# Two small copies per attention head, from VectorE to ScalarE

## The diff under test

`ksub` and `qsub`, the copies of sampled keys and queries at the head of the chain, are issued on ScalarE's queue and count on its semaphore. Everything after them is as it was.

```diff
         def emit_mhat_chain(h):
             hb = h % 2
             st.chain_toks[hb] = {}
-            tok_ksub = P.do("vector", (lambda v, h=h, hb=hb: v.tensor_copy(
+            tok_ksub = P.do("scalar", (lambda s, h=h, hb=hb: s.copy(
                 ksub[hb][:, :], ksub_src(h))),
-                waits=kv_ready + [st.prev_stats[hb]], inc="ve")
-            tok_qsub = P.do("vector", (lambda v, hb=hb: v.tensor_copy(
+                waits=kv_ready + [st.prev_stats[hb]], inc="ac")
+            tok_qsub = P.do("scalar", (lambda s, hb=hb: s.copy(
                 qsub[hb][:, :], qh[hb][:, 0:S:16])),
-                waits=[tok_qh[hb], st.prev_stats[hb]], inc="ve")
+                waits=[tok_qh[hb], st.prev_stats[hb]], inc="ac")
             tok_stats = P.do("tensor", (lambda t, hb=hb: t.matmul(
                 st_ps[:, 0:S // SUB], qsub[hb][:, :], ksub[hb][:, :], start=True, stop=True)),
                 waits=[tok_ksub, tok_qsub, st.tok_stats_red, st.tok_bcast_copy, P.tok("ac")],
```

## The program it belongs to

```python
# per core: x is (2048, 2048); 16 heads of 128
qkv = x @ Wqkv.T + b                  # one shared k and v head (first attention)
scores = q @ k.T / sqrt(128); causal; softmax; ctx = attn @ v
x = layernorm(x + ctx @ out_w.T + out_b)
fused = x @ (Wa * col_scale)          # second attention: 16 heads of q, k, v
attn = softmax(causal(Qf @ Kf.T / sqrt(128)))
x = layernorm(x + (attn @ V) @ Wp)
```

## The kernel as it stood

| | before |
|---|---|
| time, median of 2 runs | 3669.14 us (3660.24 to 3678.04) |
| the profiled execution's own time | 3604.9 us |
| its span (slowest core) | 3603.3 us |
| spans of the 8 cores | 3534.0 to 3603.3 us |
| TensorE busy | 2773.1 us (77%) |
| VectorE busy | 995.7 us (28%) |
| ScalarE busy | 1044.3 us (29%) |
| chain that ended last: PE, DMA, issue, DVE, ACT | 63%, 21%, 6%, 5%, 3% |

### One profiled run, no edit

One profiled execution on the slowest core, in us unless ns is written; L12 is line 12 of the kernel. 1 busy time (PEld: TensorE's weight loads), 2 busy tenths in 40 slices (PEclk: granted clock), 3 DMA queues, 4 the chain that ended last, 5 costly groups with the idle time before them and its releaser, 6 DMA issues.

```text
span 3603.3 us, 32234 instructions; the slowest of 8 cores (3534.0 to 3603.3 us)
## 1 busy us (share of the span) xinstructions
PE 2773.1 (77%) x10357; PEld 977.0 (27%) x10566; DVE 995.7 (28%) x1751; ACT 1044.3 (29%) x1850; POOL 109.5 (3%) x174
## 2 busy tenths in 40 slices
PE   1677773877788788990999777898778877777698
PEld 0223220222222223440444332343222222222243
DVE  0111111444444452332000000000344444444243
ACT  0000002444555452330111111111355544444122
POOL 1000000000000000001000000010100000000100
PEclk8777766888888888995999989899788888888899
DMA  9533239000000006986877667896400000000754
GB/s 158 103 67 70 64 78 159 23 24 22 23 23 18 22 18 147 238 238 115 153 170 194 143 153 151 169 186 183 76 22 24 18 23 22 22 23 16 184 181 147
DMA packets 516114, 348.70 MB, mean 97 GB/s; under 512 B 347760, under 2 KB 497264, under 8 KB 507760
## 3 DMA queue, kind: packets, MB, share of 16 engines
q10 hardware_dynamic: 174336, 167.78, 15.9%
q1 hardware_dynamic: 248672, 119.05, 13.4%
q0 software_dynamic: 92944, 59.79, 13.2%
HBM read 287.33 MB, written 75.50 MB: 101 GB/s over the span
## 4 chain that ended last, share of the span: by engine, by line
PE 63%; DMA 21%; issue 6%; DVE 5%; ACT 3%; POOL 1%; SPq 0%; DVEq 0%; ACTq 0%; POOLq 0%
PE proj_ps L853 10%; PE proj_ps L301 8%; DMA vtok<-vstage 8%; PE c1op_ps L619 6%; PE c2op_ps L619 6%; PE a2l_ps L529 5%; PE a2c_ps L532 5%; PE a1l_ps L529 5%; PE a1c_ps L532 5%; PE a2s_ps L503 3%; PE a1s_ps L503 3%; DMA x2t_win<-x2t_spill 3%; PE a2bc_ps L413 2%; PE a1bc_ps L413 2%; DMA worows<-wout 2%
## 5 line engine op out<-in xcount | busy, mean ns | idle before, releaser
L853 PE MATMUL proj_ps<-x2t_win,wagrp 128*128 128x512 bf16 x3011 | 705.1, 395 | 199.2 <-issue 89.1
L512 ACT ACTIVATE a1ptile<-a1s_ps,a1mbias 128x512 bf16<-128x512 f32 (+3 forms) x640 | 386.2, 622 | 337.4 <-PE a1s_ps L503 317.9
L853 PEld LDWEIGHTS proj_ps<-x2t_win,wagrp 128*128 128x128 bf16 x3072 | 308.3, 101 | 596.0 <-issue 265.1
L512 ACT ACTIVATE a2ptile<-a2s_ps,a2mbias 128x512 bf16<-128x512 f32 (+3 forms) x640 | 386.0, 622 | 276.8 <-PE a2s_ps L503 255.1
L301 PE MATMUL proj_ps<-xT,wqT 128*128 128x512 bf16 x1129 | 323.6, 457 | 156.9 <-DMA wqT<-wqrows 96.1
L529 PE MATMUL a1l_ps<-a1ptile,ones_c 128*1 128x512 bf16 (+3 forms) x640 | 234.8, 367 | 125.4 <-DVE a1ptile L518 80.1
L529 PE MATMUL a2l_ps<-a2ptile,ones_c 128*1 128x512 bf16 (+3 forms) x640 | 233.2, 364 | 66.3 <-DVE a2ctx_sb L419 33.1
L619 PE MATMUL c1op_ps<-outwT,c1ctx_win 128*128 128x512 bf16 x1002 | 231.5, 382 | 2.5 <-issue 2.0
L532 PE MATMUL a1c_ps<-a1ptile,vtok 128*128 128x512 bf16 (+3 forms) x619 | 233.2, 377 | 0.0
L532 PE MATMUL a2c_ps<-a2ptile,vtok 128*128 128x512 bf16 (+3 forms) x620 | 231.9, 374 | 0.0
L503 PE MATMUL a1s_ps<-a1qh,kt 128*128 128x512 bf16 (+3 forms) x620 | 220.0, 383 | 5.4 <-issue 3.4
(11 more groups left out here) (134 smaller groups left out, 1713.0 us busy)
## 6 DMA issues: line engine op xcount, KB each, us to landing
x2t_win<-x2t_spill ACTq DMA_DIRECT2D x48, 2048.0 KB, 10.4
qf_spill<-qstage SPq DMA_DIRECT2D x128, 128.0 KB, 1.9
c1x_win<-x ACTq DMA_DIRECT2D x16, 1024.0 KB, 10.8
x_spill<-c1y_rows SPq DMA_DIRECT2D x16, 1024.0 KB, 11.1
c2x_win<-x_spill ACTq DMA_DIRECT2D x16, 1024.0 KB, 10.9
out<-c2y_rows SPq DMA_DIRECT2D x16, 1024.0 KB, 8.0
wagrp<-wa POOLq DMA_DIRECT2D x32, 480.0 KB, 18.2
wqrows<-wqkv POOLq DMA_DIRECT2D x18, 512.0 KB, 6.2
```

What stands on the lines that cost most here:

```text
L512: s.activation(ptile[sb_i][:, 0:n], sp[:, (q0 - w * 512):(q0 - w * 512) + n], AF.Exp, bias=mbias[:, hb:hb + 1])),
L853: last = t.matmul(pst[:, :], wg[:, c * (GF * 128) + g_in * 128: c * (GF * 128) + (g_in + 1) * 128], x2t_win[wbx][:, c * SW2:(c + 1) * SW2] ...
```

## Expected

It took TensorE, standing still between a head's first and second query window, to wait longest for VectorE's queue. 2 x 14 x 1.1 us = 31 us off 3669 gave 3638 us, range 3605 to 3668.

## Timing with the edit

Run time went down by 1.5%.

| | before | after |
|---|---|---|
| time, median | 3669.14 us | 3575.95 us |
| ratio of the runs that can be compared, 95% interval | | 0.9848 [0.9793, 0.9903] |
| the same, timed again (five rounds) | | 0.9912 [0.9878, 0.9946] |
| span of the profiled execution | 3603.3 us | 3574.4 us |
| both attention stages, mean of 8 cores | 1624.4 us | 1590.1 us |

The medians are of all executions; the ratios leave out those in which a die stood at a lower clock, so the change's effect is read from the ratios. The kernel became about 1% faster: 55 us by the first timing, 32 us by the second, 34 us by the attention stages of the two traces.

The account below looks back on a forecast made before the run.

Parts of the forecast that it names:

- The mechanism: Head's shift in both attentions: both copies leave VectorE's queue for idle ScalarE, so the reciprocal alone holds the maximum.
- The size: Both attention stages: 2 x 14 x 1.1 us = 31 us less, or 0.84% of 3669 us.
- The term of 1.1 us for each shift: VectorE's maximum in the shift starts at about 1274.5 rather than 1275.58, 1.1 us less, all on the path.
- The count of 14 shifts per attention: A previous head's reciprocal stands ahead of 14 of 16 shifts in each attention; the first two have none.
- Two inputs: ScalarE's copies: about 0.8 us for both, estimated from a 0.37 us exponential, matmul at about 1271.8; no load wait mentioned.
- The way to the other side: TensorE, idle for less time, is granted a lower clock: losing 0.02 costs about 37 us, kernel ends at about 3675 us.

## Looking back

### Why the prediction was right

**The mechanism was right and is the main cause.** The prediction said that the two copies stood behind the 3.34 us reciprocal in VectorE's queue and held up the statistics matmul (the scores of the sampled keys and queries, of which the maximum and the transpose make the head's shift), that ScalarE was idle at that time, and that with the copies on ScalarE all three would hide behind the reciprocal. With the change the maximum follows 3.27 us after the reciprocal's start instead of 4.46, in every one of the 28 shifts with a reciprocal in front, and the transpose 3.87 instead of 5.14: 28 x 1.27 = 35.6 us. Both attention stages together fell from 1624.4 to 1590.1 us, by 34.3. It is the place in the queue that paid, not a lighter VectorE: with that reciprocal cut from 512 columns to 64 (the rest left out), moving the copies brought 10.7 us in the stages, 8 of them by what still stood ahead of the copies on VectorE, and doing ScalarE's copies twice on top of the change left the stages as they were (1589.4 us).

**The size was 31 us and came out at 32 us by the second timing and 34 by the attention stages.** The term of 1.1 us for each shift measured 1.27. The maximum started 1.19 us sooner, right at the reciprocal's end (forecast: 1275.58 to 1274.5, 1.08 us), and the transpose another 0.08 us sooner, since a maximum queued directly behind the reciprocal took 0.35 us instead of 0.42. The count of 14 shifts per attention held. The ratio forecast, 3638 to 3669 or 0.9915, lies outside the interval of the first timing (0.9848, 0.9793 to 0.9903) and in the middle of that of the second, of five rounds (0.9912, 0.9878 to 0.9946). The median after, 3575.95 us, lies below the range of 3605 to 3668, because the 3669 us that it was set from, the median of two executions, was high: in the second timing the executions of the kernel before that were compared took 3583 to 3612 us.

**Two inputs were off and cost nothing.** ScalarE's copies were put at 0.8 us together and took 0.63 and 0.42; in the last shift of the first attention the second one also waited 0.61 us for the load of the next head's queries, of which the prediction said nothing. Both lie in the reciprocal's shadow: there the matmul began at 1258.16 and the reciprocal ended at 1260.04. With each copy done twice about half a microsecond more of that shadow was used, again for nothing.

**The way to the other side did not come.** The prediction feared that a TensorE that idles less is granted less clock (0.02 of it was to cost 37 us). The cores' mean clock went from between 0.852 and 0.869 to between 0.855 and 0.874. In the steady heads of core 2, time at half the clock (2 x (1 - granted clock) of the time) fell from 15.0 to 13.6 us a head, by as much as the head itself, 49.0 to 47.7 us. The time saved was time at half clock; inside the attention nothing was taken back.

**A trace names the last releaser, not the reason.** The statistics matmul waited 57.0 us for qsub, the copy of the queries, in the 16 heads of the second attention. With qsub alone on ScalarE it waited 44.6 us in 14 heads for ksub, the copy of the keys, and 10.3 us in the other two for qsub, and a shift became only 0.19 us shorter. What both copies stood behind on VectorE was the reciprocal, which that row doesn't name: with it cut to 64 columns and both copies still there, the time from its start to the transpose fell from 5.14 to 2.28 us.

**What stays open.** The first timing gave 55 us, 20 us more than the attention stages lost; the second didn't repeat it, and no stage of the traces shows it. Outside the attention the traces vary too much to tell whether a few microseconds came back: the second projections took 816.2 us before and 825.0 and 829.8 with the change, as means of the cores, while the mean span of the cores, over the executions of the second timing, fell by 29.5 us (standard error about 3).

### What to carry to other kernels

When a busy engine waits for a short instruction, look at what stands ahead of that instruction on its own queue: here two copies of a quarter of a microsecond cost over a microsecond a head, since they and the matmul after them could not start until a 3.34 us reciprocal had ended. Moving such work to an engine that is idle just then pays even if it is slower there, up to the end of the long instruction; more than that isn't to be had while something else on the path still waits for it. Where the path can be cut at the long instruction itself, that is the larger prize: shortening it to 0.54 us (with part of its columns left out) took 89 us off the attention stages, the move 34.

### What the runs showed of the hardware that was not expected

**The clock adds steps of its own to a small gain.** In every head that works out a shift TensorE falls to half its clock around the wait for it and comes back in the next window of queries. With qsub alone on ScalarE the attention stages lost 13.8 us, of which the time from the reciprocal to the transpose explains 28 x 0.19 = 5. There, two heads of the first attention on core 5 had the same such time (4.95 us and 4.96), but lasted 48.1 and 49.4 us. Windows of that kernel: the 4 us ahead of the transpose and those from 9 to 13 us after it, for the one head and then the other (us, then busy us and count of PE, PEld, DVE, ACT and POOL, granted clock, DMA share, GB/s):

```profile
842.38:846.38 4.00, 0.37 (x1) 0.14 (x2) 3.02 (x3) 0.00 (x0) 0.00 (x0) 0.51 0.00 0
855.38:859.38 4.00, 4.00 (x16) 1.18 (x15) 1.58 (x5) 2.12 (x4) 0.00 (x0) 0.91 0.00 0
890.49:894.49 4.00, 0.38 (x2) 0.14 (x2) 3.01 (x3) 0.00 (x0) 0.00 (x0) 0.50 0.00 0
903.49:907.49 4.00, 4.00 (x11) 0.62 (x9) 1.21 (x4) 1.75 (x3) 0.00 (x0) 0.53 0.00 0
```

0.50 is the lower level, 1.2 GHz, and 1.00 the upper, 2.4 GHz. In the 4 us ahead of the transpose, with TensorE busy for 0.37 to 0.38 us, the clock is 0.50 to 0.51 in both; in the second head it stays there about 3 us longer, and 11 matmuls run in the time of 16. In the kernel before, heads of core 2 behind the second lasted 48.2 to 50.4 us in the same way, but 47.4 to 48.4 with the change. Moving qsub alone cut a head behind the second, as the mean of 26 on each of 8 cores, from 49.00 to 48.63 us, and its time at half clock from 15.04 to 14.49 us. Of these 0.55 us, 0.19 is the shorter wait; the other 0.36 is work, which by an estimate from the two levels takes half as long at the upper one, 0.18 us less. Together that is the 0.37 us, and 26 x 0.18 is about 5 of the 8.5 us beyond the shorter wait; the rest stays open. That the shift's length sets this step was not tried by itself. The Trainium skill, "TensorE: Matmul & The Clock Gate", section "HAM oscillation — how this bites in real kernels", describes a matmul loop whose wait in each round sends TensorE to half clock in each round; the heads of this trace agree, with 0.50.

**Small strided copies.** The same copies took 0.27 and 0.25 us on VectorE and 0.64 and 0.42 us on ScalarE (every 8th of 2048 and every 16th of 2048 bf16, 256 and 128 a partition). The Trainium skill, "VectorE: DVE Perf Modes", section "The TRN2 errata — SBUF-src ops pay a fixed extra latency per instruction", gives 224 cycles plus the element count over a speed-up factor, at 1.2 GHz, for ScalarE from SBUF; with the factor at 1 that would be an estimate of 0.40 and 0.29 us. The trace is 0.24 and 0.13 us above it, and the measurement decides. A ScalarE copy from SBUF without such steps, 2048 f32 to bf16 (L710), took 1.90 us in the trace after, where that figure makes an estimate of 1.89. So the steps of 8 and 16 elements are a likely cause, but no copy of this size without them was timed.

**A one-partition reciprocal is long.** 512 elements on one partition took 3.34 us and 64 took 0.54: 2.80 us for 448 elements, 6.25 ns each.
